# 72 small products of zeros at the head of TensorE's program in an attention and experts kernel

## The diff under test

A new semaphore is raised when DVE has zeroed kbd. PE waits for it, and then makes 72 products of a 128x128 part of kbd with 64 columns of another part, all zeros, into the bank ob. Nobody reads them. Then PE waits for the projection's inputs as before. All later instructions of PE, the loop of the experts among them, lie that much further on in its program. No other engine's program changes, except for the signal on one memset of DVE.

```diff
@@ semaphores
-        kv_full, p_set = sem("kv_full"), sem("p_set")
+        kv_full, p_set, kbd_zeroed = sem("kv_full"), sem("p_set"), sem("kbd_zeroed")
@@ PE's program
+            pe.wait_ge(kbd_zeroed, 1)
+            for n in range(72):
+                pe.matmul(ob[:, 0:64], kbd[:, 0, :], kbd[:, 1, 0:64])
             pe.wait_ge(proj_loaded, 48)
             for n in range(2 * HP):
@@ DVE's program
             v.memset(zrow[:, :], 0.0)
-            v.memset(kbd[:, :, :], 0.0)
+            v.memset(kbd[:, :, :], 0.0).then_inc(kbd_zeroed, 1)
             v.memset(vbd[:, :, :], 0.0)
```

## The computation

```python
x = x + _L0_xattn_ref(_layernorm(x, axis=-1), ctx_1024, ctx_1024, mask, Wq, Wk, Wv, Wo, inv_temp)
# in the cross-attention
k = (mem_keys @ Wk).reshape(b, s, H, D).transpose(0, 2, 1, 3)   # H = 16, D = 64, s = 64
v = (mem_values @ Wv).reshape(b, s, H, D).transpose(0, 2, 1, 3)
...
# in the second layer, after self-attention with 16 heads of 16
hn2 = _layernorm(x, ln2_g, ln2_b).reshape(-1, h)                 # 4096 x 256
idx = jnp.argmax(hn2 @ gate_w + gate_b, axis=-1)                 # one of 8 experts
mid = relu(einsum('th,ehf->etf', hn2, w1) + b1[:, None, :])      # f = 1024
y = einsum('etf,efh->eth', mid, w2) + b2[:, None, :]
return x + y[idx, arange(4096)].reshape(b, s, h)
```

## Where the time went without the edit

| | us |
|---|---|
| median of 3 runs | 1497.4 (1496.12 to 1498.84) |
| the profiled execution, its own time | 1491.84 |
| its span | 1489.8 |
| PE busy | 1318.9 (89%) |
| DVE busy | 963.5 (65%) |
| ACT busy | 861.3 (58%) |
| POOL busy | 602.7 (40%) |

### One profiled run, no edit

How to read it: one execution, slowest core, us unless ns; L and a number is a source line. 1 busy time by engine, 2 the same in 40 slices (tenths; PEclk the granted TensorE clock), 3 DMA queues, 4 the chain that set the end, 5 groups by cost and what they waited for, 6 DMA issues and landing times. The chain is left out here.

```text
span 1489.8 us, 27385 instructions
## 1 busy us (share of the span) xinstructions
PE 1318.9 (89%) x7074; PEld 924.4 (62%) x7074; DVE 963.5 (65%) x6215; ACT 861.3 (58%) x2059; POOL 602.7 (40%) x752
## 2 busy tenths in 40 slices
PE   6846799999999999999999999998963999888896
PEld 2435467477567566656756757645533888777885
DVE  1495997997998899799799799734325222222221
ACT  2423468878878878868878887778730222222221
POOL 5035325235335334434524523601012666555663
PEclk9968899999999999999999999999965999999999
DMA  6201454365165075255444426437213552465551
GB/s 233 78 1 36 93 106 88 80 142 108 44 157 118 27 166 108 55 115 116 100 90 119 107 72 137 92 90 157 40 51 134 172 174 66 127 213 171 175 172 26
DMA packets 106556, 162.19 MB, mean 109 GB/s; under 512 B 36882, under 2 KB 57752, under 8 KB 102328
## 3 DMA queue, kind: packets, MB, share of 16 engines
q1 hardware_dynamic: 88328, 107.56, 30.9%
q0 software_dynamic: 18096, 53.19, 11.3%
HBM read 162.33 MB, written 47.06 MB: 141 GB/s over the span
## 5 line engine op out<-in xcount | busy, mean ns | idle before, releaser
L920 ACT ACTIVATE pt<-fr 128x512 f32<-128x512 f32 x512 | 276.9, 609 | 48.3 <-PE fr L569 45.0
L1145 DVE CUSTOM_DVE_ANT_0 over<-fr,over 128x256 f32<-128x256 f32 x512 | 197.1, 417 | 90.5 <-ACT over L930 88.0
L930 ACT ACTIVATE over<-fr 128x256 f32<-128x256 f32 x512 | 183.6, 387 | 48.8 <-PE fr L569 38.3
L569 PE MATMUL fr<-qs,ks 128*128 128x512 f32 x512 | 188.2, 452 | 3.5 <-DVE nmax L1145 2.1
L569 PE MATMUL fr<-ks,qs 128*128 128x256 f32 x512 | 177.7, 365 | 14.9 <-DVE nmax L1145 9.4
L1249 POOL TENSOR_TENSOR m<-m,e 128x1024 f32<-128x1024 f32 x32 | 75.8, 2370 | 216.5 <-DVE m L1075 216.5
L569 PEld LDWEIGHTS fr<-qs,ks 128*128 128x128 f32 x512 | 89.5, 190 | 103.6 <-issue 64.0
L569 PEld LDWEIGHTS fr<-ks,qs 128*128 128x128 f32 x512 | 99.2, 194 | 71.9 <-DVE nmax L1145 34.5
L569 PE MATMUL fr<-kd,qs 128*128 128x256 f32 x512 | 140.6, 287 | 0.0
L740 PE MATMUL ob<-pt,v 128*32 128x512 f32 x1024 | 136.3, 605 | 1.1 <-ACT pt L920 0.5
L569 PE MATMUL xs<-M,xnT 128*128 128x512 f32 x256 | 120.5, 593 | 1.3 <-ACT xnT L797 1.3
(11 more groups left out here) (201 smaller groups left out, 2866.4 us busy)
## 6 DMA issues: line engine op xcount, KB each, us to landing
parts_d<-parts SPq DMA_DIRECT2D x32, 512.0 KB, 3.6
ks<-parts_d SPq DMA_DIRECT2D x128, 128.0 KB, 4.0
qs<-parts_d SPq DMA_DIRECT2D x128, 128.0 KB, 4.2
xy_d<-xy SPq DMA_DIRECT2D x32, 256.0 KB, 2.0
kd<-diff_d SPq DMA_DIRECT2D x128, 64.0 KB, 4.2
xyf<-xy_d SPq DMA_DIRECT2D x32, 256.0 KB, 4.0
rows_d<-row SPq DMA_DIRECT2D x32, 256.0 KB, 3.2
xb<-x SPq DMA_DIRECT2D x16, 256.0 KB, 2.8
```

The lines of the kernel that those rows point to most:

```text
L569: return pe.matmul(o, l, r, start=first, stop=last)
L920: act.activation(pt[:, t % 2, h, :], fr_bank(b, "st", 16 * g + n)[:, :], ACT.Exp, scale=D ** -0.5)\
L930: act.activation(over[:, (16 * g + n + 64 * b) % NREL, :], fr_bank(b, "fs", 16 * g + n)[:, S // 2:S], ACT.Relu)\
L1145: v.tensor_tensor_reduce(rest, fr_bank(b, "fs", 16 * g + n)[:, 0:S // 2], rest, 1.0, -BIG, ALU.add, ALU.max, nmax[:, g % 2, 4 * h + t:4 * ...
```

## A guess before measuring

Vector work was taken to bound the thousand microseconds after the start. From 1497.4 us, 1.5 us for the earlier start and 1.5 us for the experts' loop were subtracted: 1494.4 us, range 1480 to 1506.

## Timing with the edit

The kernel now needs 1.0% more time.

The changed kernel takes 1511.93 us (median of 10 runs, 1507.84 to 1514.79) against 1496.04 us (median of 10, 1488.03 to 1501.4): a ratio of 1.0105, 95% interval 1.0084 to 1.0126. It is slower by 15.9 us, more than 0.2%. The forecast was 1494.4 us and its range ended at 1506.

The account below looks back on a forecast made before the run.

Parts of the forecast that it names:

- the length of the products: At PE's start: 144 matmuls of 0.06 to 0.12 us each, begun at 2.06 us, end at 12.5 to 21 us.
- some 2 us for a slow clock at first: In the products at PE's start: the allowance for the slow clock, some 2 us, within the end at 12.5 to 21.
- a late end: At the keys' projection: slow products bring PE late to the second 16 matmuls, which costs most of the 2.9 us.
- the 2.9 us of gain: In the keys' projection: the second 16 matmuls take 6.9 us instead of 9.79; 1.5 us of it was taken.
- the pause before 23.32 us: In the keys' projection: PE stands from 19.53 to 23.32 us; closes if the first 16 matmuls end at about 22.
- a second spell of half clock: In the keys' projection after the pause: the clock stays up, so the second 16 matmuls save 2.9 us.
- The carrying on: From the start onward: the vector work that bounds the next thousand microseconds starts earlier by the gain, taken as 1.5 us.
- The slower side: In the experts' loop: its stall falls where nothing hides it, 1 us more per round, 1513 us; slower had chance 0.25.
- The wait of 2.6 us for an unknown releaser: In each of the experts' loop's 17 rounds: a stall that moved code can shift, remove or double; 17 us either way.

Follow-up runs that it names:

- a kernel with the loop 312 instructions further on: The changed kernel with six products of zeros, 512 columns wide, added ahead of its 72 narrow ones; 1504.88 us in one run.
- the first four experiments: Kernel before with no-ops (0.9995); changed kernel with no-ops (1.0112), with 36 products instead of 72 (0.9998), with 18 products of 512 columns instead (1512.26 us).

## Review

### Why the prediction was wrong

The forecast was 1494.4 us with a range up to 1506, the result 1511.93 us against 1496.04.

**The main cause.** The 144 matmuls of the products run at 1.2 GHz from the first to the last, 0.215 us each, 30.98 us in all. They end 23 us after the weights for the keys have arrived, and PE, which takes its work in order, begins the keys at 32.89 us instead of 9.80. Of these 23.1 us, 6.7 are won back within the keys' projection, which has no pause and one slow start instead of two. The other 16.4 us arrive at DVE's first work on scores (74.98 us against 58.61), are still 15.5 us at the last product of the attention stage, and account for the 15.9 us of the medians. With 36 products instead of 72 that first work was only 1.5 us late and the ratio to the kernel before was 0.9998 (0.9982 to 1.0014).

**The term that was mis-sized: the length of the products.** The forecast gave 0.06 to 0.12 us for a matmul of 64 columns, "some 2 us for a slow clock at first", and an end at 12.5 to 21 us. The upper price was right at the higher clock: behind six products of 512 columns the same 144 took 0.112 us each. What failed was the 2 us. It supposed that a busy PE gets its clock whatever it does. In the kernel before, the clock rises 5.3 us after wide matmuls begin; here 31 us of narrow ones didn't raise it, and it rose 5.3 us into the keys. The Trainium skill, TensorE: Matmul & The Clock Gate, Part 1 (the HAM clock gate), has the warm-up as a budget of time, whatever the number of matmuls. By that rule these products would have been done at 2.4 GHz but for their first microseconds; the trace disagrees, with 0.215 us for each of 144.

The price could have been read in the kernel before. There PE makes 32 matmuls of 40 columns after a wait of 18.4 us, when the tokens are placed:

```profile
1135.05 7.02 PE L1514 MATMUL ob<-at_tile,at_row 128*128 128x40 f32 x32 [18.38 <-DVE at_row L1437]
```

They take 0.22 us each, and the granted clock is 0.50 from the first to the last of them, for 7.0 us.

**The missing term: a late end.** The forecast let products that end late cost no more than most of the 2.9 us of gain, and its slower end came from the experts' loop alone. But each microsecond by which the products outlast the point where the keys can still catch up, about 16.5 us (32.95 - 16.4), is paid in full: 72 products end 16.6 us behind it and cost 16.4.

**The mechanism of the gain was there, but no kernel got the gain.** The forecast expected the pause before 23.32 us to close and a second spell of half clock to go, 2.9 us for the latter. Both went: the keys' 32 matmuls took 16.4 us and not 23.15. With 18 wide products of zeros, which end at 20.5 us, they took even 13.9 us. But they then started so late that the values' matmuls began at 34.27 us, against 32.95 before. None of the five kernels with products had the first scores at DVE earlier than the kernel before (59.14 us at the least, against 58.61 and 57.66 in its two traces). Fewer wide products, to end at about 15 us, were not tried.

**The carrying on was right.** The forecast let the start of the vector work carry to the end. It nearly does: the delay was 16.4 us there and 15.5 at the last product of the attention stage. When the changed kernel was run again, beside slower runs of the kernel before (1508.9 us), the two delays were 16.7 and 14.3 us and the ratio 1.0112 (1.0081 to 1.0144).

**The slower side was named with the wrong reason.** The forecast put it at 1513 us, by 1 us more in each of 17 rounds of the experts' loop. That the time fits is luck, for the reason doesn't. On one chip, executions with the loop 0, 72, 144 and 288 instructions further on had experts' stages of 372.3, 371.7, 372.7 and 373.1 us. In the first comparison the stage was 3.6 us longer in the one profile after than in the one before, and a kernel with the loop 312 instructions further on had 5.0 us more, in one execution. So a cost of the place of a few microseconds isn't excluded; 17 us is. The wait of 2.6 us for an unknown releaser, from which the forecast reasoned, isn't once a round: DVE had it 16 times before and 18 times after, in changing order. What raises it stays open. The Trainium skill, Runtime: NRT & Kernel Launch, Instruction fetch mechanics, says that a taken branch to a target outside the two blocks of code that are held stalls the engine. In the kernels before and after, PE's program has no transfer between 1200 and 1440 us, while the loop turns, so that no such fetch was needed there.

### What to carry to other kernels

Filler work for a waiting in-order engine has to end before the wait does, and is to be priced at the clock that it will itself run at. To raise TensorE's clock here, 36 matmuls of 512 columns took 18.6 us and did it, where 144 of 64 columns took 31.0 us and did not; look in the trace for a stretch of the shape that you mean to add, and read its granted clock. A delay at the head of a long chain that one engine bounds comes out nearly whole at the end, so the first work of that engine is the place to measure it. And before a run with added instructions is used as a control, look in the trace for a sign that they were there: here the transfers that fetch the program showed that two runs with no-ops had none.

### What the hardware showed beyond that

- Narrow matmuls didn't raise the clock here but kept it: after 31 us of them at 1.2 GHz it was still there, and after 16 us of them at 2.4 GHz too. 512 columns aren't needed to raise it: in the experts' stage of the kernel before, matmuls of 128 columns begin at 1148.4 us at a granted clock of 0.50, and it is 1.00 from 1152 us on.
- From the first matmul of 512 columns to the rise of the clock it took 3.5 to 5.8 us in the eight traces, so that the start of one and the same kernel shifts by 1 us: the values' matmuls began at 32.95 us in one and at 31.96 in the other.
- Zeros and real numbers run at the same pace in narrow matmuls, 15.62 us for 72 either way, and neither raised the clock; zeros of 512 columns did.
- In f32 a matmul of 64 columns takes 0.112 us at the higher clock, hardly less than one of 128 columns (0.117), and 0.215 at the lower. The 128x128 weight load that each has ahead of it would explain this; that wasn't isolated.
- The granted clock of a stretch says 1.00 for the time ahead of the first change that the trace holds, also where matmuls take 0.85 us instead of 0.43. The spacing of the weight loads tells the clock there.
- The kernel before took 1496 us in the first comparison and 1509 beside the first four experiments. The experts' stage has it: from the placing products to the end 355 us of the kernel before there and 372.3 here, while the attention stage from the first scores to its last product took 1048 to 1051 us in all eight traces. The unknown wait of DVE goes with it: 16 to 19 times in the four executions with a short stage (354.8 to 359.8 us), 24 to 26 times in the four with a long one (371.7 to 373.1).
